# GpSimd's order in the second half of a convolution: an early tile's norm steps behind the odd head's products

## What was changed

GpSimd's instructions stay the same and only their order changes. Before, each early tile's three small steps stood ahead of the products of an odd head; now they stand right behind them, ahead of the next even head's products. For the first tile that is: before, products 19, 20, small steps of tile 0, products 21, 22; after, products 19, 20, 21, small steps of tile 0, products 22.

```diff
                 for part in range(NG - 1):
                     pair_of_heads(6 + part)
                     shared_lo(2 * part, 2 * part + 2)
-                for e in range(EARLY):
-                    pair_of_heads(stream_head(e) // 2)
-                    rstd3(pool, e)
-                for i in range(stream_head(EARLY) // 2, CH // 2 - 1):
-                    pair_of_heads(i)
-                products(pool, CH // 2 - 1, 1)
+                for i in range(stream_head(0) // 2, CH // 2):
+                    products(pool, i, 1)
+                    for e in range(EARLY):
+                        if 2 * i == stream_head(e) + 2:
+                            rstd3(pool, e)
+                    if i < CH // 2 - 1:
+                        products(pool, i + 1, 0)
```

## The computation

```python
def _L0_xattn_ref(k, v, q, ssm_kernel, D, head_dim):      # k = v = ctx, q = layernorm(x)
    kv = jnp.einsum('bhil,bhjl->bijhl', k_, v_)            # 32 heads of 8
    y = jnp.fft.irfft(jnp.fft.rfft(kv, n=2 * L) * jnp.fft.rfft(ssm_kernel, n=2 * L), n=2 * L)[..., :L]
    out = y + kv * D[None, None, None, :, None]
    out = jnp.einsum('bijhl,bhil->bjhl', out, q_)
    ...
x = x + _L0_xattn_ref(ctx_2048, ctx_2048, _layernorm(x), ssm_kernel, D, 8)
x = x + _L0_ffn_ref(_layernorm(x), ...)                    # 16 experts, 4 per token, and a shared one
```

## Baseline

| what | value |
|---|---|
| time, median of 3 runs | 926.69 us (924.92 to 928.87) |
| profiled execution | 926.22 us, its span 924.2 us |
| TensorE (PE) busy | 861.9 us, 93% of the span |
| VectorE (DVE) busy | 575.7 us, 62% |
| ScalarE (ACT) busy | 375.9 us, 41% |
| GpSimd (POOL) busy | 383.1 us, 41% |
| chain that ended last | PE 64%, DVE 15%, issue 9%, ACT 5% |

### Profiler output for the unedited kernel

The page is one execution under the profiler, slowest core; times in us unless marked ns, Lnnn a source line. Parts: engine busy times, 40 slices in busy tenths (PEclk is TensorE's granted clock), DMA queues, the critical chain, the costliest instruction groups (busy, mean ns, idle before and its releaser), DMA issues.

```text
span 924.2 us, 14017 instructions
## 1 busy us (share of the span) xinstructions
PE 861.9 (93%) x4369; PEld 710.7 (77%) x4369; DVE 575.7 (62%) x883; ACT 375.9 (41%) x604; POOL 383.1 (41%) x385
## 2 busy tenths in 40 slices
PE   4899999999899999889999877999999999999995
PEld 3788888888777777668787765777877777778774
DVE  4557666575659999999759755454444544454431
ACT  3323222332133433333553224555555455555552
POOL 2300000001036686542523122665666566665644
PEclk9899999999999999999999999999999999999998
DMA  9400000000026534330210255898788888888757
GB/s 323 144 1 1 1 0 0 0 0 1 12 57 188 178 114 103 114 93 22 85 60 6 84 183 179 227 188 216 188 205 184 191 208 199 192 185 211 188 115 90
DMA packets 49346, 109.45 MB, mean 118 GB/s; under 512 B 8800, under 2 KB 9312, under 8 KB 49184
## 3 DMA queue, kind: packets, MB, share of 16 engines
q0 software_dynamic: 17024, 40.48, 23.2%
q1 hardware_dynamic: 32288, 68.55, 22.8%
HBM read 78.35 MB, written 30.65 MB: 118 GB/s over the span
## 4 chain that ended last, share of the span: by engine, by line
PE 64%; DVE 15%; issue 9%; ACT 5%; DMA 3%; SPq 1%; POOL 1%; POOLq 0%; DVEq 0%; ACTq 0%
PE PS L194 16%; PE PS L196 16%; PE PS L195 16%; PE PS L205 7%; DVE QY L892 4%; PE PS L1444 2%; PE PS L571 2%; ACT wh L1253 2%; PE PS L512 2%; DVE term L886 2%; DMA QY<-in_owT 1%; DVE QY_rounded L1700 1%; ACT hTh L1245 1%; DVE term L876 1%; DVE wl L1695 1%
## 5 line engine op out<-in xcount | busy, mean ns | idle before, releaser
L194 PE MATMUL PS<-QY_rounded,wh 128*128 128x512 f32 (+1 forms) x376 | 153.6, 408 | 1.9 <-DVE LG L1582 0.9
L196 PE MATMUL PS<-QY_rounded,wl 128*128 128x512 f32 (+1 forms) x376 | 146.8, 391 | 0.0
L1174 POOL DMA_INDIRECT out_y<-QY,idy x72 | 118.5, 1646 | 41.6 <-ACT QY L1264 24.5
L195 PE MATMUL PS<-QY_rounded,wh 128*128 128x512 f32 (+1 forms) x312 | 120.2, 385 | 0.0
L1710 DVE TENSOR_TENSOR hTl<-hh,hTh 128x512 fp32r<-128x512 f32 (+1 forms) x41 | 27.8, 679 | 117.3 <-ACT hTh L1245 117.3
L1156 POOL DMA_INDIRECT xg<-xs_d,idx x72 | 84.8, 1178 | 32.3 <-issue 16.1
L205 PE MATMUL PS<-qER,Tz 128*128 128x288 f32 x320 | 82.7, 414 | 8.8 <-DVE low_rounded L733 5.8
L258 POOL TENSOR_SCALAR var_eps<-mean_var 128x2 f32<-128x2 f32 x15 | 3.3, 219 | 197.9 <-DVE mean_var L369 197.9
L196 PEld LDWEIGHTS PS<-QY_rounded,wl 128*128 128x128 f32 x376 | 70.9, 189 | 15.1
L205 PEld LDWEIGHTS PS<-qER,Tz 128*128 128x128 f32 x320 | 61.1, 193 | 27.4 <-DVE low_rounded L733 6.8
L194 PEld LDWEIGHTS PS<-QY_rounded,wh 128*128 128x128 f32 x376 | 71.4, 190 | 13.9 <-ACT hh L1241 1.0
(11 more groups left out here) (207 smaller groups left out, 1852.3 us busy)
## 6 DMA issues: line engine op xcount, KB each, us to landing
ws<-in_gu_w SPq DMA_DIRECT2D x38, 512.0 KB, 5.3
ws<-in_dn_w SPq DMA_DIRECT2D x20, 512.0 KB, 5.8
C<-in_ctx SPq DMA_DIRECT2D x32, 256.0 KB, 2.6
Tz<-kpad_d SPq DMA_DIRECT2D x32, 256.0 KB, 3.3
xs_d<-xn SPq DMA_DIRECT2D x16, 256.0 KB, 2.0
out_y<-X SPq DMA_DIRECT2D x16, 256.0 KB, 5.9
X<-in_x SPq DMA_DIRECT2D x1, 3072.0 KB, 19.7
xg<-xs_d,idx POOLq DMA_INDIRECT x72, 4.5
```

What stands on the lines that cost most here:

```text
L194: pe.matmul(out_, lh, rh, start=first, stop=False)
L195: pe.matmul(out_, lh, rl, start=False, stop=False)
L196: return pe.matmul(out_, ll, rh, start=False, stop=last)
L1174: nc.gpsimd.indirect_dma_start(out=out, out_offset=bass.IndirectOffsetOnAxis(ap=idy[:, t:t + 1], axis=0), in_=yo[:, t], in_offset=None, co ...
```

## A guess before measuring

The prediction took VectorE to set the pace in the early tiles' stretch, with TensorE waiting for it. Its terms, 4.3 - 0.8 + 1.0 = 4.5 us gained, gave 922.2 us, range 918.8 to 926.2.

## Measured

About level: a run takes 0.42% less time than it did.

The changed kernel takes 921.4 us in the median of 20 runs, the kernel before 926.32 us in as many. The ratio is 0.9958, with a 95% interval of 0.9945 to 0.9971: 0.42% faster, 3.9 us (2.7 to 5.1) of 926.32 us. The two medians by themselves are 4.9 us apart, a ratio of 0.9947, which lies within that interval. The profiled execution has a span of 922.3 us, before 924.2 us; it is one of the longer ones, and the stretch of the change is read from it, not the whole. In the new file the lines behind L811 carry a number one higher: L886 is L887 now.

The account below looks back on a forecast made before the run.

Parts of the forecast that it names:

- the collision: Early tiles: the gain comes from GpSimd's products no longer running beside VectorE's terms behind; no chance given.
- the earlier products: Rival at the early tiles: the gain comes from TensorE getting the odd head's products sooner; no chance given.
- VectorE bounds the stretch, and TensorE's waits are for VectorE: Early tiles' stretch: VectorE has hardly a gap; TensorE's odd-head matmuls at 364.76 had waited 1.37 us for its first terms.
- GpSimd's products for head 21 start near 357.85 and end near 360.2: First early tile: products put first start near 357.85, not 360.44, and end before L886 starts at 361.14.
- Four times 1.07 us off the terms behind, 4.3 us: Four early tiles, VectorE's L886: 2.01 us falls to 0.94 us each, 4.3 us in all, all on the path.
- 0.8 us lost to the small steps and the next even head's products: Early tiles: estimated 0.8 us taken off, as small steps and next even head's products now touch the following L886.
- 1.0 us, on chance, for TensorE's clock at the fourth tile: Fourth tile's matmuls, 6.58 instead of 5.09 us: shorter waits probably remove that 1.5 us; 1.0 us counted.
- Nothing of it given back later: Behind the convolution: none of the 4.5 us is lost again, as TensorE carries the chain there.

## Looking back

### Why the prediction was right, and which of its terms were off

The early tiles are four tiles of tokens whose norm is worked in between the convolution's heads. The main cause of the gain is VectorE's first instruction with two SBUF inputs behind each early tile (the terms behind, L886), which took 2.01 us while GpSimd's products ran beside it and takes 0.95 us now that they are over before it starts. Four of them bring 4.15 us on TensorE's side: its odd heads 21, 23, 25 and 27 start sooner by 1.05, 1.01, 1.03 and 1.05 us, counted from head to head (with 0.01 us at an even head). That it is the collision and not the earlier products was shown from both sides. With the products left early and one more multiplication of 1.9 us on GpSimd at that place, the ratio to the kernel before went back to 1.0000 (0.9982 to 1.0018) from 0.9958, and against the kernel before the odd head came 0.31 us sooner where VectorE's instruction took 1.70 us and 0.30 us later where it took 2.31 us. With the old order and the products held back 1.5 to 1.9 us further, until VectorE's instruction was over, it was 0.9965 (0.9946 to 0.9985). And with fills of 1.8 us, which read nothing, in place of the multiplication, it stayed at 0.9957.

The Trainium skill has this in "SBUF — State Buffer", section "Who interferes with whom": a VectorE instruction with two SBUF inputs contends with a GpSimd instruction that reads SBUF, not with one that only writes it. The runs agree on both halves: VectorE's instruction took 1.70 and 2.31 us beside the multiplication and 0.95 us beside the fills. Whether it matters that the multiplication has two inputs and not one was not tried.

Point by point:

- VectorE bounds the stretch, and TensorE's waits are for VectorE. Right: the wait before head 21 fell from 1.37 to 0.31 us, that before head 27 from 2.50 to 1.44 us.
- GpSimd's products for head 21 start near 357.85 and end near 360.2, before the terms behind, and the small steps of the tile's norm are over by about 361.5. Right for the products: 358.08 to 360.39, in an execution that runs 0.2 us later, and the terms behind start at 361.36. The small steps ended at 362.44, as the last of them met the terms behind and took 1.01 us; ScalarE's norm began at 364.71 all the same, before at 364.86.
- Four times 1.07 us off the terms behind, 4.3 us. Right: 1.06, 1.06, 1.03 and 1.06 us, 4.2 us.
- 0.8 us lost to the small steps and the next even head's products, a guess with no row behind its size. Off in size and place: the next terms behind took 1.00, 0.95, 0.94 and 0.95 us, which costs next to nothing. It was heads 26 and 27, where no small steps are left, that lost 0.40 us: 1.83 + 1.08 us after, 0.94 + 1.57 us before, since head 26's now runs beside a product. TensorE's heads 29 and 30 came 0.29 and 0.11 us later, from head to head.
- 1.0 us, on chance, for TensorE's clock at the fourth tile. Too small: it was 1.46 us in the profiled execution: 6.58 us for head 27's 20 matmuls, with a granted clock of 0.82 in the 9.3 us around their start, became 5.12 us at 1.00. With the new order at the fourth tile alone (ratio 0.9994, 0.9972 to 1.0016) the trace shows the same, after a wait of 1.45 us in place of 2.50, so the three shorter waits before it weren't needed. Each is one profiled execution.
- The sum within the convolution: 4.15 + 1.47 - 0.40 = 5.22 us from the start of head 20 to that of head 31 (66.24 before, 61.02 after). The prediction's terms come to 4.5 us.
- Nothing of it given back later. This step failed in the profiled execution: behind the convolution TensorE ran longer at the lower of the two clock levels, 1.2 GHz (granted clock 0.52 from 426.70 to 433.80 us), over its last gating matmuls and the first of the shared expert (13 of these over 0.55 us, before 8). From the start of head 31 to the shared expert's first wait for ScalarE it took 19.34 instead of 17.76 us, 1.58 us more, and from there to the end of the span 483.9 instead of 482.4 us. The ratio's 3.9 us (2.7 to 5.1), where the convolution gained 5.2, fits such a loss and doesn't prove it, as the two medians are 4.9 us apart. How much of it belongs to the change stays open: in the one profiled execution of each other kernel the first of these stretches took 19.37 us with the fills added, 17.77 us with the products held back, and 16.2 us both with the multiplication added and with the new order at the fourth tile alone.

The forecast of 4.5 us lies within the measured 2.7 to 5.1 us partly by luck, as errors stand against each other: the losses in the convolution were smaller than the 0.8 us allowed for and the gain from the clock larger, and a loss behind it, as far as there is one in most executions, was left out.

### What to carry to other kernels

Where VectorE sets the pace and GpSimd works beside it, look at one VectorE line with two SBUF inputs and compare its shortest with its longest length: the difference is what GpSimd's timing costs, and an order of GpSimd's work that fills the time in which VectorE reads PSUM or reduces a single input gives it back without removing any work. Here the reduction took 2.29 us beside the moved products and 2.27 us with GpSimd idle, and the larger of the terms ahead, which read PSUM, 1.21 us both ways. A small wait ahead of a long GpSimd instruction is dear if it pushes that instruction onto such a line; put the short, late-ready steps behind the long one. Whether a shift helps is settled by what it now runs beside, not by its being earlier: here products held back 1.5 to 1.9 us gave nearly the same gain as products brought forward.

### What had not been expected of the hardware

The hold-up goes both ways. In the changed kernel GpSimd's tiny steps now meet VectorE's terms behind and wait in turn; the timeline at the second tile:

```profile
372.28 1.40 POOL L705 TENSOR_TENSOR rstd<-var_eps,nhalf 128x1 f32<-128x1 f32 x1
372.31 0.95 DVE L887 TENSOR_TENSOR term<-Y,Q 128x768 f32<-128x768 f32 x1
```

In the kernel before, the same step was:

```profile
371.40 0.57 POOL L705 TENSOR_TENSOR rstd<-var_eps,nhalf 128x1 f32<-128x1 f32 x1
```

The step took 1.40 us where it took 0.57 us before, and VectorE's 0.95 us did not change. Nobody waits for the step at that time, so the cost moved to the engine that has time to spare.

The spread of one kernel's times goes with the granted clock: of the changed kernel's 20 runs the three at a mean granted clock of 0.982 took 924.86 to 925.98 us, and the one at 0.989 took 918.83 us. A single profile of such a kernel can hide or double a gain of 4 us; only the stretch of the change can be read from it.
